# Running counts copied by ScalarE to 16-bit blocks, and weighted sums with PSUM column numbers and one tile word a batch

### What is the reference?

```
# layer 0: per-edge softmax weights w (4 heads), values V gathered by source
agg = segment_sum(w[:, :, None] * V[src], dst, N)
# layer 1: sums by (type, destination), then attention over the 6 types of each node
agg = zeros(6, N, 256).at[edge_types, dst].add(msgs)
probs = softmax(einsum('nrhd,nshd->nhrs', q, k) / sqrt(hd)); attn = probs @ v
# layers 2 and 3: plain sums of the source rows over the edges of each node
agg = segment_sum(x[src], dst, N)
```

### What does the change do?

The running totals become two f32 buffers in the space of the windows. ScalarE copies each total to an unsigned 16-bit block, which is stored in place of the f32 one; four partial blocks are kept in flight instead of three, five copies instead of three sums. The copies stand between ScalarE's other work of the attention, 13 places a group. The dense sums read 16-bit blocks. `KEPT` falls from 16 to 15. In the weighted sums the column numbers that the hits compare with lie in a PSUM bank, written once by ScalarE; the other 7 banks form one ring that TensorE waits on visit by visit. The four tile numbers of a batch come from one packed word, read after the second add of the batch before; the setup phase packs it.

```diff
 # setup phase
+                    if j == 0:
+                        of_batch = tile_bc[j][0:1, 0:VT].rearrange("p (k i) -> p i k", i=VB)
+                        done(v.tensor_copy(batch_word[:], of_batch[:, VB - 1, :]))
+                        for i in reversed(range(VB - 1)):
+                            done(v.scalar_tensor_tensor(out=batch_word[:], in0=batch_word[:], scalar=float(WORD), in1=of_batch[:, i, :],
+                                                        op0=ALU.mult, op1=ALU.add))
+                        done(v.tensor_copy(env.tiles_of_batch[:], batch_word[:]))
 # attend_phase
-        ps_sum = ps(env, st, "ps_sum", [128, 2, VB, 512])
+        banks = 7
+        ps_sum = ps(env, st, "ps_sum", [128, banks, 512])
+        columns = ps(env, st, "columns", [128, 512])[:, 0:128]
...
-                def tile_of(k, i):
-                    return v.value_load(env.tile_of_visit[0:1, k * VB + i:k * VB + i + 1], min_val=0, max_val=T - 1)
+                def tiles_of(k):
+                    word = v.value_load(env.tiles_of_batch[0:1, k:k + 1], min_val=0, max_val=WORD ** VB - 1)
+                    return [((word >> (5 * i)) & (WORD - 1)).with_bounds(min_val=0, max_val=T - 1) for i in range(VB)]
...
+                        if i == 2 and k + 1 < batches:
+                            following = tiles_of(k + 1)
...
-                        v.tensor_tensor(here, here, ps_sum[0:P, k % 2, i, 0:VC], ALU.add).then_inc(summed, 1)
-                        if k + 1 < batches:
-                            following.append(tile_of(k + 1, i))
+                        v.tensor_tensor(here, here, ps_sum[0:P, (k * VB + i) % banks, 0:VC], ALU.add).then_inc(summed, 1)
...
-                    make_hits(v, env, hit[:, k % SLOTS], env.rel_dst, 128, k).then_inc(hits_made, 1)
+                    v.tensor_tensor(hit[:, k % SLOTS], columns.unsqueeze(1).to_broadcast([128, VB, 128]),
+                                    env.rel_dst[:, k * VB:(k + 1) * VB].unsqueeze(2).to_broadcast([128, VB, 128]),
+                                    ALU.is_equal).then_inc(hits_made, 1)
...
+                act.activation(columns, env.iota[:, 0:128], ACT.Copy).then_inc(cleared, 1)
...
-                    if k >= 2:
-                        pe.wait_ge(summed, (k - 1) * VB)
                     for i in range(VB):
+                        n = k * VB + i
+                        if n >= banks:
+                            pe.wait_ge(summed, n - banks + 1)
 # RunningBlocks
-    BROUGHT, SUMS = 3, 3
+    BROUGHT, COPIES = 4, 5
...
-        self.sums = sb(env, st, "running_blocks", [128, self.SUMS, BX])
+        self.copies = sb(env, st, "running_blocks", [128, self.COPIES, BX], U16)
+        self.totals = totals.rearrange("p (two n) -> p two n", two=2)
...
-            if k >= self.SUMS:
-                pool.wait_ge(self.stored[k % self.SUMS], 16 * (k // self.SUMS))
+            if k >= 2:
+                pool.wait_ge(self.copied, k - 1)
...
+    def scalar(self, act):
+        k = self.next
+        if k == BV:
+            return
+        act.wait_ge(self.summed, k + 1)
+        if k >= self.COPIES:
+            act.wait_ge(self.stored[k % self.COPIES], 16 * (k // self.COPIES))
+        act.activation(self.copies[:, k % self.COPIES, :], self.totals[:, k % 2, :], ACT.Copy).then_inc(self.copied, 1)
+        self.next = k + 1
 # dense_sum_phase
-        raw = sb(env, st, "raw", [128, raws, BX])
+        raw = sb(env, st, "raw", [128, raws, BX], U16)
 # relation_attention_phase
-KEPT = 16
+KEPT = 15
...
                     for p in range(PAIRS):
-                        if g + 1 < NS:
-                            copy_projected(g + 1, 2 * p)
-                            copy_projected(g + 1, 2 * p + 1)
+                        for q in (2 * p, 2 * p + 1):
+                            if g + 1 < NS:
+                                copy_projected(g + 1, q)
+                            running.scalar(act)
                         if g + 2 < NS:
                             copy_turned(g + 2, p)
+                        running.scalar(act)
...
                     exps(g)
+                    running.scalar(act)
+                    for q in (6, 7):
+                        if g + 1 < NS:
+                            copy_projected(g + 1, q)
+                        running.scalar(act)
                     copy_weights(g)
+                    running.scalar(act)
```

More of the change, by code:

```diff
@@ L20 @@
 I16 = mybir.dt.int16
+U16 = mybir.dt.uint16
 ALU = mybir.AluOpType
@@ L78 @@
 SLOTS = 4
+WORD = 32
 def batch_loop(engine, total, head, block):
@@ L205, in setup_phase @@
         ring_row = sb(env, st, "ring_row", [QUADS, 2])
+        batch_word = sb(env, st, "batch_word", [1, VT // VB])
         passes = [(4, P, T, VT_PAD, env.tile_of_visit), (CHUNKS // BCHUNKS, BW, BC, BV, None), (2, WN, NW, env.pairs.visits, None)]
@@ L1040, in _ @@
                 pool.memset(summand[:], 1.0).then_inc(cleared, 1)
-                pool.wait_ge(cleared, 3)
+                pool.wait_ge(cleared, 4)
                 for k in range(batches):
@@ L1053, in _ @@
             def _(v):
-                def tile_of(k, i):
-                    return v.value_load(env.tile_of_visit[0:1, k * VB + i:k * VB + i + 1], min_val=0, max_val=T - 1)
+                def tiles_of(k):
+                    word = v.value_load(env.tiles_of_batch[0:1, k:k + 1], min_val=0, max_val=WORD ** VB - 1)
+                    return [((word >> (5 * i)) & (WORD - 1)).with_bounds(min_val=0, max_val=T - 1) for i in range(VB)]
                 def add(k, tiles):
-                    following = []
                     for i in range(VB):
+                        if i == 2 and k + 1 < batches:
+                            following = tiles_of(k + 1)
                         if k * VB + i >= 2:
@@ L1063, in add @@
                         here = sum_of[i % 2][:, ds(tiles[i], 1), :].rearrange("p o c -> p (o c)")
-                        v.tensor_tensor(here, here, ps_sum[0:P, k % 2, i, 0:VC], ALU.add).then_inc(summed, 1)
-                        if k + 1 < batches:
-                            following.append(tile_of(k + 1, i))
-                    return following
+                        v.tensor_tensor(here, here, ps_sum[0:P, (k * VB + i) % banks, 0:VC], ALU.add).then_inc(summed, 1)
+                    return following if k + 1 < batches else None
                 def hits(k):
-                    make_hits(v, env, hit[:, k % SLOTS], env.rel_dst, 128, k).then_inc(hits_made, 1)
+                    v.tensor_tensor(hit[:, k % SLOTS], columns.unsqueeze(1).to_broadcast([128, VB, 128]),
+                                    env.rel_dst[:, k * VB:(k + 1) * VB].unsqueeze(2).to_broadcast([128, VB, 128]),
+                                    ALU.is_equal).then_inc(hits_made, 1)
                 v.memset(env.sums[:], 0.0).then_inc(cleared, 1)
                 v.memset(odd_sums[:], 0.0).then_inc(cleared, 1)
-                v.wait_ge(cleared, 3)
+                v.wait_ge(cleared, 4)
                 for k in range(SLOTS):
                     hits(k)
-                tiles = [tile_of(0, i) for i in range(VB)]
+                tiles = tiles_of(0)
                 for k in range(batches):
@@ L1087, in _ @@
             def _(act):
-                act.wait_ge(cleared, 3)
+                act.activation(columns, env.iota[:, 0:128], ACT.Copy).then_inc(cleared, 1)
+                act.wait_ge(cleared, 4)
                 for k in range(batches):
@@ L1100, in _ @@
                     pe.wait_ge(copied, k + 1)
-                    if k >= 2:
-                        pe.wait_ge(summed, (k - 1) * VB)
                     for i in range(VB):
-                        mm = pe.matmul(ps_sum[0:P, k % 2, i, 0:VC], hit[:, slot, i, 0:P], summand[:, slot, i, :],
+                        n = k * VB + i
+                        if n >= banks:
+                            pe.wait_ge(summed, n - banks + 1)
+                        mm = pe.matmul(ps_sum[0:P, n % banks, 0:VC], hit[:, slot, i, 0:P], summand[:, slot, i, :],
                                        start=True, stop=True)
@@ L2576, with __init__, store @@
 class RunningBlocks:
-    BROUGHT, SUMS = 3, 3
-    def __init__(self, env, st, ph):
+    BROUGHT, COPIES = 4, 5
+    def __init__(self, env, st, ph, totals):
         self.env = env
         self.brought = sb(env, st, "brought_blocks", [128, self.BROUGHT, BX], BF16)
-        self.sums = sb(env, st, "running_blocks", [128, self.SUMS, BX])
-        self.emptied, self.summed = ph.sem(), ph.sem()
+        self.copies = sb(env, st, "running_blocks", [128, self.COPIES, BX], U16)
+        self.totals = totals.rearrange("p (two n) -> p two n", two=2)
+        self.emptied, self.summed, self.copied = [ph.sem() for _ in range(3)]
         self.landed = [ph.sem() for _ in range(self.BROUGHT)]
-        self.stored = [ph.sem() for _ in range(self.SUMS)]
+        self.stored = [ph.sem() for _ in range(self.COPIES)]
+        self.next = 0
     def sync(self, sp):
```

(35 more changed lines are left out.)

### What did one profiled run look like?

The page is one execution under the profiler, slowest core; times in us unless marked ns, Lnnn a source line. Parts: engine busy times, 40 slices in busy tenths (PEclk is TensorE's granted clock), DMA queues, the critical chain, the costliest instruction groups (busy, mean ns, idle before and its releaser), DMA issues. The chain is left out here.

```text
span 5103.5 us, 70265 instructions
## 1 busy us (share of the span) xinstructions
PE 4142.4 (81%) x21605; PEld 3192.0 (63%) x21605; DVE 2765.3 (54%) x5823; ACT 1344.4 (26%) x2721; POOL 1845.0 (36%) x1628
## 2 busy tenths in 40 slices
PE   5899984664563999989999476998699999979978
PEld 2566652443552666658888465887587767758855
DVE  4588888887426999936666452001533322233354
ACT  0233330001223333322222032443100333420023
POOL 0477764554345676725666611111200000000011
PEclk9899997997686999989999777999799999989989
DMA  2599985540464666658777827997553100025300
GB/s 68 184 295 294 291 253 157 162 135 16 134 211 154 179 182 182 182 193 251 239 249 247 249 85 239 322 324 234 171 153 107 38 1 1 1 96 162 120 14 26
DMA packets 519630, 842.05 MB, mean 165 GB/s; under 512 B 80109, under 2 KB 365298, under 8 KB 519160
## 3 DMA queue, kind: packets, MB, share of 16 engines
q1 hardware_dynamic: 405810, 585.02, 35.9%
q0 software_dynamic: 62656, 189.33, 13.3%
q10 hardware_dynamic: 50820, 63.31, 3.6%
HBM read 567.81 MB, written 269.66 MB: 164 GB/s over the span
## 5 line engine op out<-in xcount | busy, mean ns | idle before, releaser
L2796 PE MATMUL sum_ps<-table_rows,block_weights 128*125 128x256 f32 x2500 | 563.2, 385 | 42.9 <-DMA table_rows<-k_table 42.8
L2796 PEld LDWEIGHTS sum_ps<-table_rows,block_weights 128*125 128x125 f32 x2500 | 463.4, 188 | 142.6 <-issue 75.6
L2610 POOL TENSOR_TENSOR running_blocks<-running_blocks,brought_blocks 128x650 f32<-128x650 f32 x320 | 439.1, 1372 | 254.9 <-DMA blocks<-running_blocks 236.9
L107 POOL DMA_INDIRECT rows_all<-kv_table,src_of_visit x416 | 439.0, 1055 | 221.4 <-issue 110.6
L2505 POOL DMA_INDIRECT gathered_rows<-k_table,src_of_chunk x392 | 407.3, 1039 | 207.7 <-issue 112.5
L2711 PE MATMUL sum_ps<-gathered_rows,hit 128*126 x1376 | 363.8, 390 | 23.4 <-DVE window_sums L2677 18.1
L2778 DVE TENSOR_TENSOR block_weights<-raw 128x625 f32<-128x625 f32 x248 | 184.6, 805 | 351.5 <-PE sum_ps L2796 322.5
L2041 DVE TENSOR_TENSOR y<-out_ps,b 128x256 f32<-128x256 f32 x120 | 50.9, 424 | 549.1 <-PE out_ps L1940 549.1
L2554 PE MATMUL block_ps<-cell_hot,low_hot 128*128 128x325 bf16 x1280 | 231.7, 304 | 139.8 <-DVE cell_hot L2544 139.2
L3288 POOL MEMSET eps<- 125x1 f32 x1 | 0.1, 98 | 917.0 <-POOLq L2738 917.0
L1104 PE MATMUL ps_sum<-summand,hit 128*125 128x261 f32 x832 | 211.6, 397 | 147.5 <-DVE odd_sums L1064 123.7
(11 more groups left out here) (494 smaller groups left out, 7931.6 us busy)
## 6 DMA issues: line engine op xcount, KB each, us to landing
w<-in_L_ffn_W SPq DMA_DIRECT2D x112, 1024.0 KB, 7.5
blocks<-running_blocks SPq DMA_DIRECT2D x320, 325.0 KB, 4.1
raw<-blocks SPq DMA_DIRECT2D x250, 325.0 KB, 3.5
v_kept<-rows_all SPq DMA_DIRECT2D x104, 512.0 KB, 5.1
v_rows<-v_kept SPq DMA_DIRECT2D x104, 512.0 KB, 3.6
visit_blocks<-block_copies ACTq DMA_DIRECT2D x320, 162.5 KB, 2.9
brought_blocks<-visit_blocks SPq DMA_DIRECT2D x320, 162.5 KB
w<-in_L_ffn_w SPq DMA_DIRECT2D x64, 256.0 KB, 3.5
```

The costliest lines, as they stand in the source:

```text
L107: pool.indirect_dma_start(env.ring[:, k % KEPT_RING, i, :], None, env.kv_table, bass.IndirectOffsetOnAxis(env.src_of_visit[:, k * VB + i:k ...
L2610: pool.tensor_tensor(self.sums[:, k % self.SUMS, :], self.sums[:, (k - 1) % self.SUMS, :], self.brought[:, k % self.BROUGHT, :], ALU.add). ...
L2796: mm = pe.matmul(sum_ps[0:P, t % banks, 0:D], weights[0:k, t % floats, h, :], rows[0:k, h, :], start=h == 0, stop=h == BH - 1)
```

### How long did it take before?

| | us |
|---|---|
| median of the runs | 5113.97 |
| the profiled execution, its own time | 5105.49 |
| its span | 5103.5 |
| weighted sums (layer 0), TensorE from first to last | 819 to 1160 |
| window attention (layer 1), projections L2999, first and last start | 2256.7 to 2851.7 |
| dense sums, TensorE (L2796), first and last start of the two | 3659.7 to 4857.7 |
| TensorE / VectorE / ScalarE / GpSimd busy | 4142 / 2765 / 1344 / 1845 |

### What did the forecast say?

The prediction took VectorE to limit the weighted sums, and GpSimd's running sums, ending behind TensorE, to decide the attention. Its sum was 5114 - 58 (weighted sums) - 27 (attention) - 5 (dense sums) + 3 (spilled group) = 5027 us, range 4970 to 5080.

### Faster or slower?

Faster: a run takes 2.5% less time than it did.

The kernel after the change takes 4984.65 us (median of 4 runs, 4979.84 to 4993.55) against 5113.63 us before in the same sessions: a ratio of 0.975, 95% interval 0.9731 to 0.9769, 129 us less. The profiled execution took 4979.84 us with a span of 4977.6 us, against 5103.5 us. The mean granted clock of TensorE is 0.919 in both.

The account below looks back on a forecast made before the run.

Parts of the forecast that it names:

- In the weighted sums VectorE is the limit: Weighted sums of the first layer: VectorE's hits (1.33 us a batch) and four adds fill over 0.31 of the 0.34 ms.
- the packed tile words move nothing much: Weighted sums: packing a batch's tile numbers into one word was given no gain of its own.
- The hits' term: Weighted sums: hits fall to about 0.7 us, 0.6 us times 103, some 62 us off, counted as 58 us.
- the hits were slow because of GpSimd, and a PSUM operand frees them: Weighted sums: hits run beside GpSimd's products at half speed; column numbers in PSUM bring them to about 0.7 us.
- the attention, 27 us forecast: Second layer's window attention: at most about 57 us won by GpSimd ending earlier, 30 us lost to copies, net 27.
- ScalarE's copies in TensorE's way: Window attention: 320 copies, 13 a group, crowd ScalarE's order and lose 1 to 1.5 us a group, 30 us.
- with stores of half the bytes GpSimd could finish with TensorE: Window attention: running sums waited 237 us for stores; halving the bytes wins at most about 57 us.
- The dense sums: Dense sums: TensorE's work, where the halved blocks shorten only the start, 5 us.
- The spilled group: Windows of the attention: one more group spilled costs 3 us.
- The way to slower: Hits stay at 1.3 us in PSUM, copies stretch 25 groups by 4 us each: about 5155 us; chance of slower 0.08.

### Why the prediction held, and which of its steps failed

The time was forecast at 5027 us, range 4970 to 5080 us, and came to 4984.65 us. So direction and range held, but the gain was 129 us where 87 were counted. The whole difference lies in the weighted sums, which gave 105.8 us where 58 were counted. That the time still fell within the range is in part luck: most of the gain came from an edit to which the sum gave nothing.

**Main cause of the gain.** In the weighted sums of layer 0, VectorE's own instruction stream had set the pace. For every batch it read four tile numbers from SBUF (the numbers that say where each result is added). When the arithmetic was made short and the four reads stayed, a batch still took 3.13 us, against 3.27 us before, and its later adds started about 0.75 us apart. The change packs the four numbers into one word. With only that done, the stage went from 340.5 to 258.5 us and the kernel from 5124.0 to 5033.1 us. With the column numbers in PSUM and the ring of PSUM banks as well it takes 234.7 us, where TensorE is busy for 215.7 us and sets the pace. This stage gives 105.8 us. The other 23.9 us come from the window attention.

**The failed step: "In the weighted sums VectorE is the limit", taken for its arithmetic, with "the packed tile words move nothing much".** The engine was the right one. Hits (the one-hot matrices) of 1.33 us and four adds of 0.42 us nearly filled the batch, so the busy time looked like the limit. But the reads were the longer of two limits, 3.13 us a batch, while the rest let a batch go at 2.49 us once they were packed (258.5 / 104). They ran ahead while the long hits were under way, and so left only one gap of about 0.3 us a batch between the adds. Two runs show this hidden limit. With GpSimd's products left out, the hits fell to 0.69 us and the stage only to 326.3 us; with the ring and PSUM column numbers but four reads, 325.9 us. In both, the saved time reappeared as gaps in front of the third and fourth add. The hits' term (62 us, of which 58 were kept) was right in its size per instruction, 1.33 to 0.68 us, and wrong in its effect: 14 or 15 us while the four reads stayed, 20.6 us on top of the packed word (255.3 to 234.7 us, both with the ring). The packed word, given nothing, was worth 82 us.

**Right: the hits were slow because of GpSimd, and a PSUM operand frees them.** It had been read from hits of 0.67 us elsewhere and from adds with a PSUM operand that never varied. With GpSimd idle and both operands in SBUF they took 0.69 us; with one operand in PSUM and GpSimd working, 0.68 us. So they did not run at half speed, as forecast, but stood still for a time. Where the hits of a batch started 0.65 us into a GpSimd product, they ended 0.55 us after that product's end and took 1.80 us. This is what the Trainium skill states on the page "SBUF — State Buffer", section "SBUF: two separate sides": VectorE and GpSimd share one port pair. Of a GpSimd instruction and a VectorE instruction with two SBUF inputs (if GpSimd's reads SBUF), the one that starts first gets the pair for its whole length, and the other blocks. The trace agrees to within 0.14 us: hits that block until the product's end would need their 0.69 us behind it, and 0.55 us were measured.

**Not seen: the ring costs when it stands alone.** Seven banks with a wait for each visit made the stage 43 us longer (383.6 us). The hits then started beside a GpSimd product each time, at a mean of 1.79 us. With the packed word it cost nothing (255.3 us with the ring, 258.5 us without). What the change needs it for is the free bank of the column numbers.

**Right, net: the attention, 27 us forecast and 23.9 us measured.** GpSimd's running sums end closer behind TensorE, which won 47.6 us (at most 57 forecast), and the projections took 23.7 us longer (30 forecast, for ScalarE's copies in TensorE's way). The trace shows where the loss lies, and it is not where the forecast looked. TensorE's waits hardly grew in sum: it waited 45.9 us for the weights of a group instead of 9.4 us, and 12.8 us for the scores instead of 43.6 us. But its products with the values, which follow the weights, took 146.3 us instead of 124.8 us, 21.5 of the 23.7 us. In 11 of 23 groups 24 of them took 7.1 us or more instead of 5.42 us, and in each of these the granted clock was 0.65 to 0.76, against 1.00 in the other 12. ScalarE's copies stand ahead of the exponentials and make the weights late. With three copies a group moved behind the exponentials, the wait for the weights fell to 4.3 us and the products with the values to 124.8 us. Why the clock fell in some groups and not in others stays open.

That order was no remedy: the kernel became some 50 us longer. For GpSimd, which ScalarE's copies pace, then worked while VectorE added output rows, and these went from 0.63 to 1.20 us each; TensorE's wait for the scores rose to 92.7 us. The same collision had cost the projections of the kernel before about 53 us: with GpSimd's additions left out, they took 541.1 us against 593.5 us.

**Wrong in its reason: "with stores of half the bytes GpSimd could finish with TensorE".** GpSimd waited 237 us for its stores, and this was read as their bytes. Five f32 buffers instead of three, with the same bytes and no copies, removed every wait for a store, let GpSimd end 7 us behind the last projection and gave 4965.0 us. So for the end of this stage depth was enough, though GpSimd then waited 160.1 us for the blocks it brings (4.7 us before). For the attention the 16-bit blocks and the 320 copies of 0.74 us were not needed.

**The small terms.** The dense sums were to gain 5 us at their starts. That term was right: TensorE's two waits for the node rows at the starts fell from 42.8 to 37.1 us, and they are 37.0 to 37.6 us in all five kernels that read 16-bit blocks and 41.4 to 42.8 us in all nine that read f32. VectorE's differences take 805 ns from 16-bit as from f32. From the first to the last product of both sums no gain is seen (1198.0 and 1199.8 us), as whole stretches vary by more. The spilled group, given 3 us, moved its stretch from 68.1 to 69.1 us, which is within what untouched stretches vary.

**The way to slower** needed hits that stay at 1.3 us in PSUM and groups stretched by 4 us. Neither came: the hits took 0.68 us, and the groups stretched by 23.7 / 25 = 0.95 us.

### What carries over to other kernels?

An engine's busy share does not show what its instruction stream does besides. Where adds or copies take a position read at run time, look at the distance between their starts: here adds that followed each other at 0.34 us stood 0.75 us apart because of the reads. Pack several positions into one word.

When GpSimd and VectorE work at the same time, put one operand of VectorE's additions in PSUM if a bank has room: in the attention this was worth some 65 us, while the one change in the order of work that was tried lost 50 us. Before halving the bytes of a transfer that an engine waits for, try two more buffers, and look whether the wait only moves to another transfer.

### What did the runs show of the hardware that was not expected?

- Reading one number from SBUF into VectorE's instruction stream spaces its instructions at 0.74 to 0.76 us (two adds without a read between them: 0.34 us). As the starts suggest, it goes on while an earlier long instruction runs, and so hides behind one: beside hits of 1.33 us the batch of before had a single gap of about 0.3 us between its adds.
- The spacing is for the read, not for the use. One read and the shifts and masks that split it into four numbers fit behind two adds, which then stand 0.37 to 0.43 us from the next; the batch takes 1.99 us in the steady part, TensorE's own pace.
- GpSimd adds two 16-bit blocks of 650 columns into a third in 1.30 us, against 1.33 us with f32 sums. Half the bytes gave next to nothing.
- Freeing an engine can cost. GpSimd at work all the time (its last sum at 2661 us) left the projections at 614.7 us, against 593.5 us where it waited for its stores and ended at 2843 us, until VectorE's row additions had a PSUM operand: 549.0 us.
- A late operand can cost TensorE more than the wait. Behind waits of 1.6 to 2.5 us for a group's weights the granted clock fell to between 0.65 and 0.76 in 11 of 23 groups, and the next 24 products took 7.1 us or more instead of 5.42 us. In sum the waits of the stretch grew by 5.3 us and the products with the values by 21.5 us.
